# Rounds of the inverse in two halves of four heads, and two sums moved from GpSimd to VectorE, in a linear attention layer on eight cores

### What does this kernel compute?

```python
A0 = jnp.tril(-(jnp.einsum('bhnid,bhnjd->bhnij', k_beta, k) * L[None, :, None]), -1)
M = eye - A0
A = solve_triangular(M, jnp.broadcast_to(eye, M.shape), lower=True, unit_diagonal=True)
v = A @ v
k_cumdecay = A @ (k_beta * decay_exp)
...
attn = jnp.tril(jnp.einsum('bhid,bhjd->bhij', k_i, k_i) * L[None])
v_new = v_i - kcd_i @ S
o_i = k_i * de @ S + attn @ v_new
S_new = chunk_total_decay * S + jnp.einsum('bhcd,bhce->bhde', k_i * dw, v_new)
...
return out + (o @ W_read.T).astype(out.dtype)
```

### Which lines change?

Each round of the inverse is split in two halves of four heads. TensorE does heads 0 to 3 in bank 0, then any transposes of rounded weights, then heads 4 to 7 in bank 1, and it raises the semaphore after each half. ScalarE casts 512 columns for each half. A half waits for the cast of the same half in the round before. The transposes, which stood last in the beat, now stand between the halves. The two sums of GpSimd go to VectorE: `nm` behind `cscale` in beat 7 (it was in beat 9), and `o` behind `qw` in beat 5. `qw` itself moves from beat 4, ahead of `beta`, to beat 5, behind `norms`. GpSimd keeps its DMA issues.

```diff
--- before.py
+++ after.py
@@ -613,30 +613,10 @@
     S = m.S
     wr = m.w["Wr"].rearrange("(c p) d -> c p d", p=128)
 
-    def nm(t):
-
-        po.wait_ge(S["p_cs"], t + 1)
-        if t >= 2:
-            po.wait_ge(S["n_pe"], NB * (t - 1))
-        po.tensor_tensor(out=m.aNM[t % 2][:], in0=m.aLM[:], in1=m.CST["negeye"][:], op=ALU.add).then_inc(S["p_nm"], 1)
-
-    def o(t):
-
-        po.wait_ge(S["c_qw"], t + 1)
-        po.wait_ge(S["p_vev"], t + 1)
-        if t >= 2:
-            po.wait_ge(S["c_oT"], t - 1)
-        po.tensor_tensor(out=m.aO[t % 2][:], in0=m.aV[t % 4][:], in1=m.aQW[:], op=ALU.add).then_inc(S["c_o"], 1)
-
     for r in range(8, 12):
         po.wait_ge(S["wt_pe"], r - 2)
         po.dma_start(out=m.aWS[r % 4][:], in_=wr[r % 8]).then_inc(S["wst%d" % (r % 4)], 16)
     for k, b in beats():
-        C, N, P = k, k + 1, k + 2
-        if b == 5 and 0 <= C:
-            o(C)
-        if b == 9 and 0 <= P < NT:
-            nm(P)
         if k == -1 and b in (4, 6, 8, 10):
             r = 12 + (b - 4) // 2
             po.wait_ge(S["wt_pe"], r - 2)
@@ -686,19 +666,16 @@
             x = pe.transpose(m.bankb(7)[:, c * 128:(c + 1) * 128], hs(m.aQD[i % 3], c), eye[:])
         x.then_inc(S["q_tr"], 1)
 
-    def newton(t, b):
+    def newton(t, b, half):
 
         Y, Z, NM = m.aY[t % 2], m.aZ, m.aNM[t % 2]
         if b == 0:
             pe.wait_ge(S["p_nm"], t + 1)
-            if t:
-                pe.wait_ge(S["n_ev"], NB * t)
-        else:
-            pe.wait_ge(S["n_ev"], NB * t + b)
+        if t or b:
+            pe.wait_ge(S["n_ev"], 2 * (NB * t + b) - 1 + half)
         if b % 2 or b == 0:
-            for j in range(2):
-                pe.matmul(m.bankf(j), eye[:], two[:], start=True, stop=False)
-        for h in range(H):
+            pe.matmul(m.bankf(half), eye[:], two[:], start=True, stop=False)
+        for h in range(4 * half, 4 * half + 4):
             lhs, rhs = (hs(NM, h), eye[:]) if b == 0 else (hs(Y, h), hs(NM, h)) if b % 2 else (hs(Z, h), hs(Y, h))
             alone = b > 0 and b % 2 == 0
             i = pe.matmul(m.headf(0, h), lhs, rhs, start=alone, stop=alone or h % 4 == 3)
@@ -767,7 +744,7 @@
 
         pe.wait_ge(S["c_tm"], t + 1)
         pe.wait_ge(S["p_vb"], t + 1)
-        pe.wait_ge(S["n_ev"], NB * (t + 1))
+        pe.wait_ge(S["n_ev"], 2 * NB * (t + 1))
         for h in range(H):
             pe.matmul(m.headf(2, h), hs(m.aY[t % 2], h), hs(m.aVB[t % 4], h), start=True, stop=False)
             i = pe.matmul(m.headf(2, h), hs(m.aY[t % 2], h), hs(m.aTM, h), start=False, stop=True)
@@ -809,7 +786,11 @@
     for k, b in beats():
         C, N, P = k, k + 1, k + 2
         if 0 <= N < NT:
-            newton(N, b)
+            newton(N, b, 0)
+        for i in tasks_at(k, b, LAG_PE):
+            quant_tr(i)
+        if 0 <= N < NT:
+            newton(N, b, 1)
         if k == -3 and b == 0:
             wb_block()
         if k == -3 and 1 <= b < 9:
@@ -844,8 +825,6 @@
                 vproj(P, 1, 4, 8)
         if b == 11 and 0 <= C:
             oproj(C, 1)
-        for i in tasks_at(k, b, LAG_PE):
-            quant_tr(i)
     for i in last_tasks(LAG_PE):
         quant_tr(i)
 
@@ -1278,10 +1257,12 @@
 
     def newton(t, b):
 
-        ac.wait_ge(S["n_pe"], NB * t + b + 1)
         if b == 0 and t >= 2:
             ac.wait_ge(S["c_w"], t - 1)
-        ac.copy(out=(m.aZ if b % 2 else m.aY[t % 2])[:], in_=m.pairf(0)).then_inc(S["n_ev"], 1)
+        out = m.aZ if b % 2 else m.aY[t % 2]
+        for half in range(2):
+            ac.wait_ge(S["n_pe"], 2 * (NB * t + b) + half + 1)
+            ac.copy(out=out[:, half * 512:half * 512 + 512], in_=m.bankf(half)).then_inc(S["n_ev"], 1)
 
     def wev(t):
 
@@ -1638,6 +1619,10 @@
         own.sync()
         v.tensor_tensor(out=heads(m.aLM[:]), in0=heads(m.aLM[:]), in1=per_head(m.acol(t, 56)),
                         op=ALU.mult).then_inc(S["p_cs"], 1)
+        v.wait_ge(S["p_cs"], t + 1)
+        if t >= 2:
+            v.wait_ge(S["n_pe"], 2 * NB * (t - 1))
+        v.tensor_tensor(out=m.aNM[t % 2][:], in0=m.aLM[:], in1=m.CST["negeye"][:], op=ALU.add).then_inc(S["p_nm"], 1)
 
     def vb(t):
 
@@ -1661,6 +1646,11 @@
             v.wait_ge(S["c_o"], t)
         v.tensor_tensor(out=heads(m.aQW[:]), in0=heads(m.aW[t % 2][:]), in1=per_head(m.acol(t, 80)),
                         op=ALU.mult).then_inc(S["c_qw"], 1)
+        v.wait_ge(S["c_qw"], t + 1)
+        v.wait_ge(S["p_vev"], t + 1)
+        if t >= 2:
+            v.wait_ge(S["c_oT"], t - 1)
+        v.tensor_tensor(out=m.aO[t % 2][:], in0=m.aV[t % 4][:], in1=m.aQW[:], op=ALU.add).then_inc(S["c_o"], 1)
 
     def ud(t):
 
@@ -1713,8 +1703,6 @@
             w_ev(b + 4) if b % 2 else None
         if b == 0 and 0 <= C:
             tm(C)
-        if b == 4 and 0 <= C:
-            qw(C)
         if b == 12 and 0 <= C:
             residual(C, 1)
         if 0 <= P < NT:
@@ -1724,6 +1712,9 @@
                 beta(P)
             if b == 5:
                 norms(P)
+        if b == 5 and 0 <= C:
+            qw(C)
+        if 0 <= P < NT:
             if b == 6:
                 mask(P)
             if b == 7:
```

### What does the profiler show before the change?

One profiled execution on the slowest core, in us unless ns is written; L12 is line 12 of the kernel. 1 busy time (PEld: TensorE's weight loads), 2 busy tenths in 40 slices (PEclk: granted clock), 3 DMA queues, 4 the chain that ended last, 5 costly groups with the idle time before them and its releaser, 6 DMA issues.

```text
span 2420.9 us, 43461 instructions; the slowest of 8 cores (2405.4 to 2420.9 us)
## 1 busy us (share of the span) xinstructions
PE 2047.1 (85%) x15350; PEld 1126.6 (47%) x15424; DVE 1700.2 (70%) x2303; ACT 1202.9 (50%) x1429; POOL 104.8 (4%) x77
## 2 busy tenths in 40 slices
PE   2567777777548999999878999999997789999998
PEld 1455555555324555555444545555433345555554
DVE  6888888888525888888734666666657567777775
ACT  3477777776412222222227999999983122222221
POOL 1111111111000000000100000000000000000000
PEclk8689999998868999999989999999999899999999
DMA  7533333333290111111651111010064701111111
GB/s 175 129 108 114 105 119 115 105 99 90 73 320 23 62 62 62 62 62 53 123 139 19 11 19 10 10 10 2 2 210 148 235 0 53 53 53 53 53 44 53
DMA packets 86993, 195.84 MB, mean 81 GB/s; under 512 B 23544, under 2 KB 29048, under 8 KB 86784
## 3 DMA queue, kind: packets, MB, share of 16 engines
q1 hardware_dynamic: 62576, 180.45, 22.9%
q0 software_dynamic: 24208, 12.61, 4.5%
HBM read 150.57 MB, written 55.05 MB: 85 GB/s over the span
## 4 chain that ended last, share of the span: by engine, by line
PE 73%; DVE 8%; ACT 7%; issue 6%; DMA 3%; SPq 2%; DVEq 0%; ACTq 0%; POOLq 0%
PE PS L903 24%; PE PS L919 12%; PE PS L1025 11%; PE PS L1026 6%; PE PS L1017 5%; ACT a_y L1284 3%; PE PS L704 3%; PE PS L802 2%; PE PS L700 2%; PE PS L885 2%; PE PS L749 1%; DMA f_xi<-xa_scr 1%; PE PS L1138 1%; DVE a_qd L1569 1%; DMA f_xi<-xb_scr 1%
## 5 line engine op out<-in xcount | busy, mean ns | idle before, releaser
L903 PE MATMUL PS<-f_wg,f_xqt 128*128 128x512 bf16 (+1 forms) x1536 | 552.7, 368 | 40.9 <-ACT f_xqt L1399 29.6
L903 PE MATMUL PS<-f_wu,f_xqt 128*128 128x512 bf16 (+1 forms) x1536 | 550.2, 367 | 0.0
L1469 ACT ACTIVATE b_p<-PS 128x1024 bf16<-128x1024 f32 x512 | 504.8, 1025 | 50.3 <-PE PS L1017 37.1
L1417 ACT ACTIVATE f_sil<-PS 128x512 bf16<-128x512 f32 x192 | 107.8, 561 | 492.4 <-PE PS L903 492.4
L919 PE MATMUL PS<-f_wdn,f_hqt 128*128 128x512 bf16 x1408 | 309.1, 379 | 4.9 <-ACT f_hqt L1408 4.9
L1853 DVE TENSOR_TENSOR f_h<-PS,f_sil 128x512 bf16<-128x512 f32 x192 | 124.3, 647 | 258.1 <-ACT f_sil L1417 240.2
L1025 PE MATMUL PS<-b_p,b_v 64*128 64x512 bf16 x1024 | 288.0, 376 | 7.1 <-PE PS L1026 4.9
L1026 PE MATMUL PS<-b_p,b_v 64*128 64x512 bf16 x1024 | 289.9, 378 | 0.0
L903 PEld LDWEIGHTS PS<-f_wg,f_xqt 128*128 128x128 bf16 x1536 | 152.2, 99 | 200.1 <-issue 55.3
L903 PEld LDWEIGHTS PS<-f_wu,f_xqt 128*128 128x128 bf16 x1536 | 152.2, 99 | 155.7 <-issue 10.3
L1408 ACT COPY f_hqt<-PS 128x1024 bf16<-128x1024 bf16 (+1 forms) x96 | 86.7, 942 | 260.0 <-PE PS L885 260.0
(11 more groups left out here) (200 smaller groups left out, 3456.1 us busy)
## 6 DMA issues: line engine op xcount, KB each, us to landing
a_st<-wg SPq DMA_DIRECT2D x22, 512.0 KB, 4.7
a_st<-wu SPq DMA_DIRECT2D x22, 512.0 KB, 4.3
f_wdn<-wdq_scr SPq DMA_DIRECT2D x4, 2816.0 KB, 22.1
f_wg<-wgq_scr SPq DMA_DIRECT2D x10, 1024.0 KB, 16.8
f_wu<-wuq_scr SPq DMA_DIRECT2D x10, 1024.0 KB, 17.5
a_x<-x SPq DMA_DIRECT2D x16, 512.0 KB, 5.1
xa_scr<-a_x SPq DMA_DIRECT2D x16, 512.0 KB, 4.3
a_st<-wd SPq DMA_DIRECT2D x16, 512.0 KB, 4.5
```

Source lines behind the costliest of these rows:

```text
L903: i = pe.matmul(m.bankf(b + w, ncols), m.fXQT[:, kc * 128:(kc + 1) * 128], W[:].rearrange("p (r q) -> p r q", q=D)[:, 4 * nch:4 * nch + nc ...
L1417: ac.activation(out=m.fSIL[:, (nch % 2) * 512:(nch % 2) * 512 + ncols], in_=m.bankf(2 * (nch % 2), ncols), func=AF.Silu).then_inc(S["g_sil ...
L1469: ac.activation(out=m.bP[s % 8][:], in_=m.pairf(2 * (s % 2)), func=AF.Exp, scale=0.125).then_inc(S["b_exp"], 1)
```

### How fast was the old version?

| what | us |
|---|---|
| median of 3 runs (lowest, highest) | 2425.65 (2421.25, 2476.77) |
| the profiled execution, its own time | 2422.41 |
| its span on the slowest core | 2420.9 |
| busy in the span: TensorE / VectorE / ScalarE / GpSimd | 2047.1 / 1700.2 / 1202.9 / 104.8 |

### What did the forecast say?

It took the cast-and-matmul loop through three engines, with VectorE just under it, to bound the linear attention. Up to 95 us saved, limited by VectorE's floor to 27 to 50, was taken as 42: 2384 us, between 2350 and 2425.

### What happened to the run time?

The kernel now needs 1.5% less time.

The kernel takes 2386.8 us (median of 4 runs, 2385.5 to 2387.3) where the kernel before took 2424.7. The ratio is 0.985, with a 95% interval of 0.9836 to 0.9863. By that ratio it is 36 us less, 1.5%.

The account below looks back on a forecast made before the run.

Parts of the forecast that it names:

- The loop of cast and matmuls binds, and half casts shorten it: Linear attention before about 660 us: each inverse round waits for a ScalarE cast, which waits for TensorE; half casts shorten this.
- ScalarE's side: Inverse rounds: four matmuls less ahead of a cast come on top of TensorE's shorter wait; no size given.
- 0.46 us in each of 208 rounds, up to 95 us: Inverse rounds: the next starts four heads after a half cast, 561 ns against 1019, saving about 0.46 us each, up to 95.
- VectorE as the floor: Linear attention, 80 to 640 us: VectorE, an estimated 94% busy after the change, keeps the 95 us from all arriving.
- 21 us more of ScalarE and 21 us more of VectorE: Linear attention: half casts add 103 ns of ScalarE a round, 21 us; 32 sums at 663 ns add 21 us on VectorE.
- named that as a chance only: VectorE in linear attention: GpSimd's leaving might shorten VectorE's own passes, one way to a gain of up to 50 us.
- The fill of VectorE was to rise partly because `qw`, the pass that scales one part of the output, waits later: Linear attention: VectorE reaches an estimated 94% busy from 86% as rounds come sooner and `qw` no longer waits early for ScalarE.
- The strongest way to the other side: Linear attention: VectorE's 21 us land on the path, second halves hold back ScalarE's queue; about 2447 us, no chance of its own.
- The floor's sum: Linear attention, 80 to 640 us: 480 us of VectorE work plus 21, at 94% busy, takes 533 us, gaining 27.
- The step from 27 to the 42 us: Linear attention: gain taken as 42 us, between 27 and up to 50 if VectorE is busier or its passes get shorter.

### Why was the prediction right, and which step of it missed?

The prediction was 2384 us, within 2% and a little faster, and 2386.8 us was measured. The main cause of the 36 us is the split of each round of the inverse in two halves of four heads with a cast each: with that alone the kernel before took 2390.2 us (ratio 0.9867, 0.9849 to 0.9884), 32 us less, and with the rest of the change but whole rounds it took 2418.1 us (0.9983, 0.9971 to 0.9995), 4 us less.

- **The loop of cast and matmuls binds, and half casts shorten it: right.** TensorE's wait for the odd rounds' casts fell from 88.8 to 50.8 us between 150 and 600 us. Both sides of the hand-off count. When TensorE had to wait for both half casts again, and only ScalarE could start early, 17 us of the gain were left (0.9931, 0.9907 to 0.9955), so about 20 us belong to TensorE's earlier start. The prediction priced the latter and named ScalarE's side without a price.
- **0.46 us in each of 208 rounds, up to 95 us: this term was mis-sized.** The half rounds alone brought 32 us, both sides together. The waits told in part beforehand that it was too large: between 150 and 600 us TensorE waited for a cast ahead of 72 odd rounds and, by the same view, 29 even ones, 101 times in all, where some 167 rounds fall in that stretch. A half cast took up to 606 ns, not the 561 ns taken from a pass of another function, so the step is 0.41 us, and 101 x 0.41 us is 42 us in 450 us, an estimate of 52 us for the 560 us of the stage. Even that is an upper bound, as VectorE holds part of the gain back.
- **VectorE as the floor: right in kind, too hard in degree.** It was to be about 94% busy and was 90% (403.68 of 450 us). With 46 us of its rounding work left out, the changed kernel fell by 26 us; with the same passes, 48 us there, left out of the kernel before, that fell by 15 us. So VectorE does hold back part of the gain: with the lighter VectorE the change is worth 48 us, not 36. The 15 us also show that VectorE already held the kernel before back, at 85% busy. Between 150 and 600 us TensorE has new waits for VectorE, 14.4 us for the residual sum and 5.7 us for the mask, that it did not have before.
- **21 us more of ScalarE and 21 us more of VectorE: both sizes held, but VectorE's work did not grow.** The casts grew by 18 us, and the 32 sums took 22.2 us. The latter were paid back: beside GpSimd's sums VectorE's rounding passes had taken 1377 and 1324 ns, and without them 1191 ns, and the integer pass between them 702 and 676 ns, 23.6 us in all. The prediction named that as a chance only; it is the reason why the sums cost nothing. Moved alone they gave 2419.4 us (0.9989, 0.9978 to 0.9999). In all VectorE was busy 535.8 us of the first 667 us before the change and 532.6 of the first 630 behind it.
- **The fill of VectorE was to rise partly because `qw`, the pass that scales one part of the output, waits later: wrong as a source of time.** With `qw` alone moved one beat later, 31 us of idle time ahead of it went, and the time stayed (1.0008, 0.999 to 1.0026). The wait stood ahead of another pass of VectorE instead, 30.6 us of it.
- **The strongest way to the other side** had VectorE's sums land wholly on the path and the second half, behind the transposes, hold back ScalarE. Neither came: the sums moved alone cost nothing, and with the transposes at the end of the beat again the changed kernel took 2385.9 us (0.9852, 0.9832 to 0.9871), the same.

That the number came so near is partly luck. The floor's sum, 480 us of VectorE's work and 21 more at 94% busy, gave 533 us for the stretch of 560 and so a gain of 27. By the trace it was 473 us of work from 80 to 640 us, which did not grow, at 90% busy: two misses, of the work and of the fill, that pull in opposite directions. The step from 27 to the 42 us that were forecast was a choice between 27 and 50 and not a sum. What stays open is how the 4 us of the two parts on VectorE divide; the intervals of these runs are as wide as that.

### What carries over to other kernels?

Where two engines hand one tile back and forth, split it so that each starts on the half that is done, and price it by the number of waits in the trace times the step, not by the number of rounds. That is still an upper bound: here it gives 52 us, where the rounds would give 95 and 32 came. Idle time ahead of one pass of an in-order engine that is not the bottleneck is not by itself a gain to be had: 31 us of it moved to another pass here and the time stood still. When an engine at 85% stands close under the loop, take work out of it in one run before and one after the change, which shows in microseconds how much of the next gain it will withhold.

### What did the runs show of the hardware?

GpSimd's sums lengthened some of VectorE's passes. In the timeline of the kernel before (start us, length, what):

```profile
313.01 2.12 POOL L629 TENSOR_TENSOR a_o<-a_v,a_qw 128x1024 bf16<-128x1024 bf16 x1 [21.12 <-DVE a_qw L1662]
...
313.88 2.32 DVE L1558 SCALAR_TENSOR_TENSOR a_st<-a_st,qcol 128x1024 f32<-128x1024 f32 x1
...
323.36 1.28 DVE L1583 BATCH_NORM_STATS2 lcol<-a_x 128x6 f32<-128x512 f32 x2
323.55 2.13 POOL L621 TENSOR_TENSOR a_nm<-a_lm,c_negeye 128x1024 bf16<-128x1024 bf16 x1 [8.42 <-DVE a_lm L1639]
...
325.82 1.23 DVE L1558 SCALAR_TENSOR_TENSOR a_st<-a_st,qcol 128x1024 f32<-128x1024 f32 x1
```

And two statistics passes of the kernel after, where GpSimd does no sums:

```profile
317.21 1.28 DVE L1564 BATCH_NORM_STATS2 lcol<-a_x 128x6 f32<-128x512 f32 x2
```

The VectorE pass with two inputs from SBUF that began at 313.88, inside a sum of GpSimd, took 2.32 us; the same pass at 325.82, with GpSimd idle, took 1.23 us. The statistics passes at 323.36, with one input, ran beside GpSimd's other sum and took 1.28 us for two, as they did at 317.21 in the kernel after. The Trainium skill, SBUF — State Buffer, section "Who interferes with whom", says that an instruction of VectorE with two SBUF inputs contends with one of GpSimd that reads SBUF, while one with a single SBUF input outside the two-port modes does not. The traces agree on both counts, with 2.32 against 1.23 us for the first kind and 1.28 against 1.28 us for the second.

A cast of 512 columns took more than half of one of 1024. This is a pair of half casts in the kernel after:

```profile
307.62 1.13 ACT L1265 CAST a_y<-PS 128x512 bf16<-128x512 f32 x2
```

Two half casts back to back took 1.06 to 1.14 us as a pair, and a whole cast 1.01 to 1.02 us, though each half counts 0.60 us by itself. The Trainium skill, ScalarE: Activation LUTs, section "What ACT_TABLE_LOAD costs", gives an ACTIVATE with immediate scale and bias as 186 ns and 0.833 ns for each column, with about 93 ns of overlap between two back to back. An estimate by it is 613 ns for 512 columns, and the trace is near it, with means of 599 and 606 ns for the casts; the overlap agrees too, since 2 x 0.60 less 0.09 is 1.11 us.
